# Three score buffers, masks seeded into PSUM by ScalarE, and head sums copied by VectorE in a two-layer graph attention kernel

### What is the reference?

```python
def _L1_gnn_ref(x1, x2, v, adj):
    q = x1.reshape(n, HEAD_SIZE, -1).transpose(1, 0, 2) * SCALE
    k = x2.reshape(n, HEAD_SIZE, -1).transpose(1, 0, 2)
    vv = v.reshape(n, HEAD_SIZE, -1).transpose(1, 0, 2)
    scores = jnp.einsum('hnd,hmd->hnm', q, k)
    scores = jnp.where(adj > 0, scores, NEG_FILL)
    attn = jax.nn.softmax(scores, axis=-1)
    out = jnp.einsum('hnm,hmd->hnd', attn, vv)
    return out.transpose(1, 0, 2).reshape(n, -1)

x = _layernorm(x + _L0_gnn_ref(x, adj, L0_gnn_W, L0_gnn_a), axis=-1)
x = _layernorm(x + _L1_gnn_ref(x, L1_gnn_x2, L1_gnn_v, adj), axis=-1)
```

### What does the change do?

There are three score buffers in banks 0 to 5, and scores are issued three groups ahead. A group's mask is now applied in one of three ways: by TensorE, by VectorE, or by ScalarE, which writes the negative numbers into the score buffer ahead of the matmuls, which then add to it. The sums `psO` lie in one bank, which has no room for the last 64 columns of the fourth row block: they are added onto its first ones, in a matmul of their own. VectorE copies them out. Transposed queries go through half a bank, in two halves. The list of absent edges is kept for even groups only, and ScalarE no longer makes a third of it ahead of layer 1.

```diff
-        psS = [bank[:, 2 * i : 2 * i + 2, :]... for i in range(2)]
-        psO = bank[:, 4:6, 0 : 2 * VW]
+        SCORES = 3
+        psS = [bank[:, 2 * i : 2 * i + 2, :]... for i in range(SCORES)]
+        WIDE = SUB - 1
+        psO = bank[:, 6, 0 : WIDE * (F1 + F) + F1]
...
-        def mask_on_pe(G):
-            return G % 4 in (0, 2) or G % 4 == 3 and not (H - 2) * GROUPS <= G < AG - 4
+        def masker(G):
+            if G == 1:
+                return "DVE"
+            kinds = ("PE", "ACT", "PE", "DVE", "PE", "ACT", "PE", "DVE")
+            if (H - 2) * GROUPS <= G < AG - 4:
+                kinds = ("PE", "ACT", "DVE", "ACT", "PE", "ACT", "PE", "DVE")
+            return kinds[G % 8]
...
 def scores(G):
-                    need(pe, e_ready, G - 1)
+                    need(pe, e_ready, G + 1 - SCORES)
+                    if masker(G) == "ACT":
+                        pe.wait_ge(seeded, seeded_before(G + 1))
+                    fresh = masker(G) != "ACT"
+                    mine = masker(G) == "PE"
...
 def weigh(G):
-                            to = r % 2 * VW
-                            nc.tensor.matmul(
-                                psO[:, r // 2, to : to + F1 + F], Ehi[:, G % RING, rows], vals[:, 0 : F1 + F], ...
-                            )
+                            to = r * (F1 + F)
+                            parts = ((0, F1 + F),) if r < WIDE else ((0, F1), (F1, F1 + F))
+                            for first, end in parts:
+                                nc.tensor.matmul(
+                                    psO[:, to : to + end - first], Ehi[:, G % RING, rows], vals[:, first:end], ...
+                                )
...
 # TensorE's order
                 for G in range(AG + 1):
-                    if G + 2 < AG:
-                        scores(G + 2)
+                    late = G + SCORES < AG and masker(G + SCORES) == "ACT"
+                    if G + SCORES < AG and not late:
+                        scores(G + SCORES)
                     if G > 0:
                         weigh(G - 1)
+                    if late:
+                        scores(G + SCORES)
...
 # ScalarE
+                def seed(G):
+                    act.wait_ge(e_ready, G + 1 - SCORES)
+                    act.activation(
+                        psS[G % SCORES].rearrange("p (k n) -> p k n", k=2), edges(G % GROUPS), ACT.Copy,
+                        scale=-MASKED / EDGE, bias=MASKED
+                    ).then_inc(seeded, 1)
...
-                act.activation(mT...[:, :, 2, :], adjT...[:, :, 3, :], ACT.Copy, scale=-1.0, bias=EDGE, ...).then_inc(mT_last, 1)
...
                     if G < AG:
                         exponent(G)
+                    if G + SCORES < AG and masker(G + SCORES) == "ACT":
+                        seed(G + SCORES)
-                        if G > GROUPS:
-                            outputs(G // GROUPS - 1)
-                    if s == 10 and G < AG:
-                        query_copy(2 * c - 1)
+                    if s in (1, 3) and G < AG:
+                        query_copy(2 * c - 1, s // 2)
...
 # VectorE
+                def outputs(h):
+                    dve.wait_ge(pv_done, (h + 1) * GROUPS)
+                    need(dve, ao_made, 2 * h - 1)
+                    nc.vector.tensor_copy(wallO[:, 0:WIDE, 0 : F1 + F], psO[:, 0 : WIDE * (F1 + F)]...)
+                    nc.vector.tensor_copy(wallO[:, WIDE, 0:F1], psO[:, WIDE * (F1 + F) :]).then_inc(o_out, 1)
...
-                    if not mask_on_pe(G):
+                    if masker(G) == "DVE":
                         low_part(G)
+                    if G and G % GROUPS == 0:
+                        outputs(G // GROUPS - 1)
```

More of the change, by code:

```diff
@@ L195, in gat_then_attention @@
         at += 2 * NT * P * 2
-        mT = view(adj_space, 0, F8, 2, GROUPS // 4, 3, IB)
+        mT = view(adj_space, 0, F8, 2, GROUPS // 2, IB)
         squares = view(adj_space, 3 * GROUPS // 2 * IB, BF16, SUB, D - P)
@@ L255, in gat_then_attention @@
         psT = bank[:, 5, 0 : P + H]
-        psS = [bank[:, 2 * i : 2 * i + 2, :].rearrange("p b n -> p (b n)") for i in range(2)]
-        psO = bank[:, 4:6, 0 : 2 * VW]
-        psQ = bank[:, 6, :].bitcast(F16).rearrange("p (k n) -> p k n", k=2)
-        psK = [bank[:, 7, 2 * NT * i : 2 * NT * (i + 1)].rearrange("p (t k) -> p t k", t=NT) for i in range(2)]
-        psM = (bank[:, 7, 4 * NT :], bank[:, 6, :])
+        SCORES = 3
+        psS = [bank[:, 2 * i : 2 * i + 2, :].rearrange("p b n -> p (b n)") for i in range(SCORES)]
+        WIDE = SUB - 1
+        psO = bank[:, 6, 0 : WIDE * (F1 + F) + F1]
+        psQ = bank[:, 7, 0 : IB // 2].bitcast(F16)
+        psQ_first = [bank[:, 4 + k, 0 : IB // 2].bitcast(F16) for k in range(2)]
+        psK = bank[:, 7, IB // 2 : IB // 2 + 2 * NT].rearrange("p (t k) -> p t k", t=NT)
+        psM = (bank[:, 7, IB // 2 + 2 * NT :], bank[:, 7, IB // 2 + 2 * NT :])
         w_in = named("w_in", 2)
@@ L304, in gat_then_attention @@
         mT_made = sem("mT_made")
-        mT_last = sem("mT_last")
+        seeded = sem("seeded")
+        low_zero = sem("low_zero")
         norm_chain = sem("norm_chain")
@@ L376, in slot, with seeded_before @@
             return 4 * ((h + 1) * CHUNKS + 1) + 3 + later
-        def mask_on_pe(G):
-            return G % 4 in (0, 2) or G % 4 == 3 and not (H - 2) * GROUPS <= G < AG - 4
+        def masker(G):
[5 more added lines that the diff above has]
+            return kinds[G % 8]
         def masked_before(G):
-            return sum(not mask_on_pe(m) for m in range(G))
+            return sum(masker(m) == "DVE" for m in range(G))
+        def seeded_before(G):
+            return sum(masker(m) == "ACT" for m in range(G))
         def edges(g):
@@ L389, in no_edges @@
         def no_edges(g):
-            return mT[:, :, g // 4, (0, 0, 1, 2)[g % 4], :]
+            return mT[:, :, g // 2, :]
         def unit_edges(m):
@@ L536, in _ @@
                 nc.gpsimd.memset(every[:], EDGE).then_inc(consts, 1)
+                nc.gpsimd.memset(wallO[:, WIDE, F1 : F1 + F], 0.0).then_inc(low_zero, 1)
                 nc.gpsimd.memset(mhalf[:], -0.5).then_inc(consts, 1)
@@ L618, in key_norms, with turn_queries @@
                     pe.wait_ge(k_sq, c * PIECES + i + 1)
-                    need(pe, k_max, c - 1)
+                    need(pe, k_max, c)
+                    if c:
+                        pe.wait_ge(qn_chain, 8)
+                        pe.wait_ge(qT_ready, 4 * c)
                     for t in range(PT):
                         last = nc.tensor.matmul(
-                            psK[c % 2][:, i * PT + t, :], ksq[:, i % 2, t * P : (t + 1) * P], of_head[:], start=True, stop=True
+                            psK[:, i * PT + t, :], ksq[:, i % 2, t * P : (t + 1) * P], of_head[:], start=True, stop=True
                         )
                     last.then_inc(k_norm, 1)
-                def turn_queries(h):
+                def turn_queries(h, k):
                     pe.wait_ge(q_lo, h // 2 + 1)
                     if h:
[L630 to L635, removed]
-                            )
+                        pe.wait_ge(qT_ready, 2 * h + k)
+                        pe.wait_ge(k_max, h // 2 + 1)
+                    elif k == 0:
+                        pe.wait_ge(x1_first, SUB)
+                    for r in range(SUB):
+                        last = nc.tensor.transpose(
+                            (psQ if h else psQ_first[k])[:, r * P : (r + 1) * P],
+                            qq[:, r, h % 2, k : k + 2, :].rearrange("p k f -> p (k f)"), ident16[:],
+                        )
                     last.then_inc(q_ps, 1)
@@ L644, in turn_norms @@
                     if part:
-                        pe.wait_ge(qT_ready, 1)
+                        pe.wait_ge(qT_ready, 4)
                     nc.tensor.transpose(psM[part][0:count, 0:P], qm[:, heads], ident[:]).then_inc(qm_turned, 1)
@@ L656, in scores @@
                     if g == 0:
-                        pe.wait_ge(qT_ready, h + 1)
+                        pe.wait_ge(qT_ready, 2 * h + 2)
                         pe.wait_ge(kT_in, (h // 2 + 1) * 8 * 16)
-                    need(pe, e_ready, G - 1)
[L660 to L664, removed]
+                    need(pe, e_ready, G + 1 - SCORES)
+                    if G == 0:
+                        pe.wait_ge(mT_made, 2)
+                    if masker(G) == "ACT":
+                        pe.wait_ge(seeded, seeded_before(G + 1))
+                    fresh = masker(G) != "ACT"
+                    mine = masker(G) == "PE"
                     for k in range(2):
@@ L669, in scores @@
                         nc.tensor.matmul(
-                            psS[G % 2][:, k * IB : (k + 1) * IB], keys[rows, jt * P : (jt + 1) * P], qT[rows, h % 2, k, :], start=True, stop=False
+                            psS[G % SCORES][:, k * IB : (k + 1) * IB], keys[rows, jt * P : (jt + 1) * P], qT[rows, h % 2, k, :],
```

(93 more changed lines are left out.)

9 lines of the change are left out of this document (2 added, 7 removed).

### What does the profiler show before the change?

The page is one execution under the profiler, slowest core; times in us unless marked ns, Lnnn a source line. Parts: engine busy times, 40 slices in busy tenths (PEclk is TensorE's granted clock), DMA queues, the critical chain, the costliest instruction groups (busy, mean ns, idle before and its releaser), DMA issues.

```text
span 563.7 us, 20820 instructions; the slowest of 8 cores (558.4 to 563.7 us)
## 1 busy us (share of the span) xinstructions
PE 489.1 (87%) x8700; PEld 387.7 (69%) x8700; DVE 491.7 (87%) x599; ACT 403.2 (72%) x507; POOL 48.3 (9%) x46
## 2 busy tenths in 40 slices
PE   1799889999999998777059899999999999999991
PEld 1699879999999998766044565666656665656551
DVE  2574999999999998999178999889997999899996
ACT  2576779888877879899029786698767986666650
POOL 2000000000000000000010014110510114120200
PEclk9979999999999999889559899999999999999997
DMA  7978644000000230029210564602492062000002
GB/s 198 317 246 253 203 172 97 5 22 22 4 23 4 91 84 23 2 83 220 89 71 1 151 150 136 174 3 58 95 247 64 1 151 11 3 1 1 2 1 76
DMA packets 33275, 50.11 MB, mean 89 GB/s; under 512 B 1944, under 2 KB 19864, under 8 KB 32672
## 3 DMA queue, kind: packets, MB, share of 16 engines
q1 hardware_dynamic: 33184, 48.79, 31.7%
HBM read 39.33 MB, written 1.07 MB: 72 GB/s over the span
## 4 chain that ended last, share of the span: by engine, by line
PE 61%; DVE 11%; ACT 9%; issue 8%; DMA 7%; SPq 3%; DVEq 0%; ACTq 0%; POOLq 0%; POOL 0%
PE bank L608 14%; PE bank L586 12%; PE bank L676 9%; PE bank L694 9%; PE bank L669 6%; PE bank L680 5%; PE bank L698 4%; DMA mask_space<-in_xT 4%; DVE mask_space L1195 3%; ACT mask_space L822 3%; ACT mask_space L891 2%; SPq L471 2%; DMA fall<-kmax_scratch 2%; DVE mask_space L1188 1%; DMA kmax_scratch<-kmx 1%
## 5 line engine op out<-in xcount | busy, mean ns | idle before, releaser
L891 ACT ACTIVATE mask_space<-bank,shift 128x1024 f32<-128x1024 f32 x128 | 142.5, 1118 | 58.7 <-PE bank L680 44.6
L1195 DVE TENSOR_TENSOR mask_space<-mask_space 128x1024 f16<-128x1024 f32 x128 | 153.1, 1231 | 16.6 <-ACT mask_space L891 11.8
L608 PE MATMUL bank<-mask_space 128*128 128x65 f16 x4096 | 138.2, 195 | 17.8 <-DVE mask_space L1039 6.6
L608 PEld LDWEIGHTS bank<-mask_space 128*128 128x128 fp8e4 x4096 | 134.1, 98 | 20.0 <-issue 19.9
L822 ACT ACTIVATE mask_space<-src_space,dst_up 128x512 fp8e4<-128x512 f32 x200 | 126.2, 707 | 0.0
L694 PE MATMUL bank<-x_hi_space,mask_space 128*128 128x129 f16 x1024 | 106.6, 221 | 6.7 <-DVE mask_space L1195 6.1
L694 PEld LDWEIGHTS bank<-x_hi_space,mask_space 128*128 128x128 bf16 x1024 | 92.0, 98 | 29.2 <-issue 17.8
L698 PE MATMUL bank<-x_hi_space,mask_space 128*128 128x65 f16 x1024 | 103.2, 193 | 0.0
L698 PEld LDWEIGHTS bank<-x_hi_space,mask_space 128*128 128x128 f16 x1024 | 90.7, 98 | 11.7 <-issue 0.3
L586 PE MATMUL bank<-w_space,x_hi_space 128*128 128x128 f16 (+1 forms) x1024 | 93.4, 224 | 3.9 <-DVE w_space L1217 1.6
L586 PE MATMUL bank<-w_space,x_lo_space 128*128 128x128 f16 (+1 forms) x512 | 91.4, 223 | 0.0
(11 more groups left out here) (121 smaller groups left out, 473.8 us busy)
## 6 DMA issues: line engine op xcount, KB each, us to landing
mask_space<-in_xT SPq DMA_DIRECT2D x8, 1024.0 KB, 13.3
hp_space<-in_x2T SPq DMA_DIRECT2D x4, 2048.0 KB, 13.0
hp_space<-in_v SPq DMA_DIRECT2D x4, 2048.0 KB, 15.0
adj_space<-in_adjT SPq DMA_DIRECT2D x5, 1024.0 KB, 5.5
x_lo_space<-x_lo_space SPq DMA_DIRECT2D x16, 256.0 KB, 5.6
mask_space<-x_lo_space SPq DMA_DIRECT2D x16, 256.0 KB, 4.9
X<-in_adjT SPq DMA_DIRECT2D x3, 1024.0 KB, 6.8
src_space<-src_scratch SPq DMA_DIRECT2D x8, 256.0 KB, 4.3
```

The costliest lines, as they stand in the source:

```text
L608: last = nc.tensor.matmul(psU[h % 2][:, k, r * F1 : (r + 1) * F1], mask[k][:, n % MASKS, t * IB + r * P : t * IB + (r + 1) * P], uw[:, n / ...
L891: act.activation(E[:, G % RING, :], psS[G % 2], ACT.Exp, bias=shift[:, h : h + 1], scale=SCALE).then_inc(e_ready, 1)
L1195: nc.vector.tensor_tensor(plo[:, G % RING, :], E[:, G % RING, :], Ehi[:, G % RING, :], ALU.subtract).then_inc(plo_done, 1)
```

### How long did it take before?

| | |
|---|---|
| Time, median of 3 runs | 567.34 us (567.07 to 567.68) |
| Profiled execution | 565.32 us |
| Its span, slowest core | 563.7 us (cores: 558.4 to 563.7) |
| TensorE busy | 489.1 us, 87% |
| VectorE busy | 491.7 us, 87% |
| ScalarE busy | 403.2 us, 72% |
| Chain that ended last, TensorE | 61% of the span |

### What was expected?

The prediction took VectorE and TensorE to set the attention stage's pace by turns. From 567.3 us it took 5 (TensorE, heads 0 to 5) and 5 (last two heads) and added 5 (VectorE's copies): 562 us, range 553 to 570.

### What happened to the run time?

New time over old: 1.0105, so slower.

The changed kernel takes 572.94 us (median of 4 runs, 571.88 to 573.79), beside 567.49 us for the kernel before: a ratio of 1.0105, with a 95% interval of 1.0086 to 1.0125. It is slower, by about 5.4 us. The profiled execution took 572.35 us, and its longest core spans 570.8 us, where the one of before had 563.7.

What follows compares the result with a forecast made beforehand.

Steps and rivals of the forecast that it cites:

- The way to slower that it named: Attention stage: seeds land among ScalarE's exponentials and key copies, a quarter of 40 us delays exponentials; 572 us; slower overall 0.24.
- 10 us of delay: Slower case, attention stage: a quarter of the seeds' 40 us on ScalarE delays the exponentials.
- 10 us of savings: Attention stage: 5 us from fewer TensorE masks in heads 0 to 5, 5 us from the last two heads.
- into idle time mostly: ScalarE in the attention stage: 36 seeds of about 1.1 us, 40 us in all, mostly fill its idle time.
- The 5 us from TensorE's stretches of heads 0 to 5: Heads 0 to 5: fewer mask matmuls save 0.11 us per group, in about half of 96 groups; 5 us less.
- VectorE's share: VectorE copies the sums of eight heads and waits for the last value sum: 0.6 us a head, 5 us more.
- The last two heads: VectorE multiplies 8 masks, not 15; TensorE then sets the pace at 1.65 to 1.7 us: 32 groups by 0.15, 5 us less.
- The third score buffer: Attention stage: TensorE runs further ahead, which should hide some handovers; nothing counted.
- The split value matmul: TensorE in the attention stage: no more columns streamed, only one more weight load; no time counted.

### Why was the prediction wrong?

The prediction had 562 us, from 553 to 570; the kernel takes 572.9. The way to slower that it named, seeds that land where ScalarE already alternates exponentials with key copies, is what happened. That its 572 us is also the time is in part luck: it had 10 us of delay beside 10 us of savings, and the runs show 4.2 us for the seeds that stood there and, in the lengths of the heads, 3.7 us of savings.

**The step that failed: that ScalarE's seeds, counted as 36 and 40 us in all, fall "into idle time mostly".** The price was about right (1.03 us each, estimated at 1.1; there are 35, 36.0 us in all). The idle time was read from windows of 30 us, in which ScalarE had 5 to 8 us free, and these mix two stretches. In groups 2 to 9 of an even head ScalarE had no idle time at all: exponential, key copy, exponential, 1.94 us a group. A group with a seed took 3.1 us there. Main cause, shown: with only the six seeds of that stretch undone and their masks made by TensorE again (from the edges of the group before, at the same cost), the ratio fell from 1.0105 to 1.0039 and the attention stage (from the first exponential to the last subtraction) from 258.5 to 254.3 us, where it had 253.7 before the change. So 6 of 35 seeds account for 4.2 of the 8.2 us by which heads 0 to 5 became longer, and for nearly all of the 4.8 us that the stage lost after the gain of the last two heads. The odd heads have 2.5 of the rest; it is taken up below. Giving all 23 seeds of heads 0 to 5 back to TensorE in this way brought less (stage 255.8 us): ScalarE's idle time ahead of exponentials then rose from 22.7 to 38.3 us (300 to 550 us, the same core).

**Not counted at all: the query copies.** The change brings ScalarE's copies of the odd head's queries from behind group 10 to behind groups 1 and 3. There ScalarE waits for transposes that TensorE does behind the value sums of the group before, which wait for VectorE, and for 2.61 us it can't go on to the next exponential, whose scores are ready (at 368.7 us, in the case where that exponential starts at 371.8). Most of that is not new: before, ScalarE stood in the same place for 1.62 us for the value sums that it copied out, and groups 0 and 1 became only 1.06 us longer. Moving the copies by one group, alone, brought only 0.6 us a pair of heads, within the spread of the time, because the stretch behind was full. Moved together with the six seeds the stage came to 253.7 us, as before the change, at a ratio of 1.0021 (0.9999 to 1.0043).

**The 5 us from TensorE's stretches of heads 0 to 5 did not come.** The prediction took TensorE to set the pace in the 30 us in which VectorE had slack, from 420 to 450 us. These lie for the most part in head 4, an even one, and the even heads became longer, by 0.35, 2.65 and 2.64 us. In heads 2 and 4 of the kernel before, ScalarE had no idle time in groups 2 to 9, and VectorE none in groups 10 to 15 (mean of the cores), so other engines than TensorE were full there. The odd heads became longer too, by 0.9, 0.9 and 0.7 us. VectorE was busy there for 30.1 of 31.6 us before and for 31.2 of 32.4 after (heads 3 and 5). With one mask multiplication per head moved from VectorE to TensorE the odd heads shortened by 0.5, 1.2 and 0.9 us, and the even heads not at all: VectorE sets the pace of the odd heads in the changed kernel. The relief of TensorE shows only in reverse: with all 23 seeds given back to it, heads 3 and 5 are 0.4 to 0.7 us longer.

**VectorE's share was undersized.** The two copies hold VectorE for 0.61 us a head (from 371.15 to 371.76 us), which is all that was counted for copy and wait together, and the waits for value sums came to 3.6 us more over the stage. The subtractions also took 158.1 us where they had 153.1, which was not foreseen. Yet putting the copies back on ScalarE made the kernel no faster (572.6 us, ratio 1.0123), since ScalarE then stood up to 3 us for the value sums ahead of an exponential: the stage became 1.9 us longer, the tail 0.7 us shorter. So the copies on VectorE are not the main cause. How much of the odd heads' 2.5 us is due to the copies and how much to the longer subtractions stays open.

**The last two heads were right in kind, and a little too high:** 3.7 us gained where 5 were forecast (1.80 and 1.73 us a group, where TensorE's pace was counted as 1.65 to 1.7). They have no key and value copies, and there ScalarE's seeds did fall into idle time: it still had 4.8 and 4.7 us free in them, where it had 10.5 and 11.7.

**The third score buffer, for which nothing was counted,** was not undone by any run. From 330 to 550 us ScalarE's idle time ahead of exponentials fell from 50.9 to 21.8 us, with the fewer masks and the third buffer together, while the seeds took 33.0 us there. A buffer lets scores run ahead, but the seeds and the exponentials share one engine's order.

**The split value matmul, counted as free, was free:** from the first to the last start of a group's value matmuls it is 0.67 us before and 0.68 after (medians of one core).

### What carries over to other kernels?

Price free time where the new work will stand: follow the engine's timeline over the groups in question, and look whether one instruction starts as the other ends. Here an engine that was 72% busy was the slowest one for eight groups of every 32, and each seed of 1.03 us there made its group about 1.2 us longer. An instruction that waits for another engine's late work also holds up everything behind it on its own engine, so a copy out of PSUM should stand where its input has long been ready.

### What did the runs show of the hardware?

VectorE and GpSimd slow each other. In the changed kernel three subtractions of VectorE take 3.49 us undisturbed, and 4.45 us beside GpSimd's two operations for a head's output (start, length, line):

```profile
395.83 3.49 DVE L1223 TENSOR_TENSOR mask_space<-mask_space 128x1024 f16<-128x1024 f32 x3
...
412.17 4.45 DVE L1223 TENSOR_TENSOR mask_space<-mask_space 128x1024 f16<-128x1024 f32 x3
```

```profile
412.31 1.55 POOL L420 TENSOR_TENSOR gat<-gat,rd 128x256 f32<-128x256 f32 x1 [3.67 <-DVE rd L1375]
414.09 1.44 POOL L423 TENSOR_TENSOR X<-X,gat 128x256 f32<-128x256 f32 x1 [0.23 <-POOL gat L420]
```

Both paid. GpSimd's first operation, a multiplication that took 0.61 us elsewhere, took 1.55: it began during VectorE's first subtraction and ended 0.48 us after that one. The first subtraction kept its 1.23 us, and the next two took 1.63 and 1.74.

In the kernel before, GpSimd's addition of a head's output took 0.64 us in four of seven heads and 4.8 to 5.0 us in the other three, one row of each:

```profile
368.65 0.64 POOL L405 TENSOR_TENSOR gat<-sum_space 128x256 f32<-128x256 f32 x1 [14.12 <-ACT sum_space L897]
...
400.12 5.00 POOL L405 TENSOR_TENSOR gat<-sum_space 128x256 f32<-128x256 f32 x1 [25.24 <-ACT sum_space L897]
```

VectorE was then in a row of operations that ended with three subtractions, and these lost nothing:

```profile
399.99 1.23 DVE L1130 TENSOR_TENSOR x_hi_space<-hp_space,x_hi_space 128x1024 f16<-128x1024 f32 x1
401.13 3.49 DVE L1195 TENSOR_TENSOR mask_space<-mask_space 128x1024 f16<-128x1024 f32 x3
```

GpSimd's addition began during the first of these rows and ended at 405.12 us, 0.5 us after the last subtraction (404.62).

The Trainium skill, in "SBUF — State Buffer" under "Who interferes with whom", says that a VectorE instruction with two SBUF inputs contends with a GpSimd instruction that reads SBUF, and that issue order decides which of the two blocks. The traces agree that the two contend, and in both places it was GpSimd, which had begun second (412.31 after 412.17, 400.12 after 399.99), that was held up first. They don't show what decides that VectorE lost 0.96 us in the one place and nothing in the other.

ScalarE wrote a 128 x 1024 mask from fp8 into PSUM in 1.03 us, no slower than its copies of that size between places in SBUF (1.04 to 1.06 us), and TensorE's matmuls added onto it.
